# Attention and mixture of experts on one core: another order of work in the attention units, and x normalised on GpSimd

**Trace summary.** One profiled execution on the slowest core, in us unless ns is written; L12 is line 12 of the kernel. 1 busy time (PEld: TensorE's weight loads), 2 busy tenths in 40 slices (PEclk: granted clock), 3 DMA queues, 4 the chain that ended last, 5 costly groups with the idle time before them and its releaser, 6 DMA issues.

```text
span 888.3 us, 23991 instructions
## 1 busy us (share of the span) xinstructions
PE 800.3 (90%) x8812; PEld 525.2 (59%) x8812; DVE 581.3 (65%) x1245; ACT 408.6 (46%) x663; POOL 380.4 (43%) x559
## 2 busy tenths in 40 slices
PE   3778999988989999988799787999999999999996
PEld 2444555544555555554355455777777778755554
DVE  5766688877789888875656674444344344347777
ACT  3235566455556655564645341444444444443331
POOL 6242446667786655654242230111111111156773
PEclk9889999999999999999999899999999999999999
DMA  4654554545454444444122031222222222233643
GB/s 152 189 174 142 157 144 139 171 126 150 145 162 124 143 126 134 125 140 126 35 75 74 36 107 48 80 83 79 80 83 78 82 81 79 90 101 104 212 141 103
DMA packets 78036, 102.59 MB, mean 115 GB/s; under 512 B 15202, under 2 KB 59362, under 8 KB 77924
## 3 DMA queue, kind: packets, MB, share of 16 engines
q1 hardware_dynamic: 60412, 66.63, 26.1%
q0 software_dynamic: 9552, 26.10, 8.9%
q10 hardware_dynamic: 7960, 8.33, 3.2%
HBM read 62.35 MB, written 38.14 MB: 113 GB/s over the span
## 4 chain that ended last, share of the span: by engine, by line
PE 53%; DVE 19%; POOL 10%; issue 7%; ACT 5%; DMA 4%; ACTq 1%; DVEq 0%; SPq 0%; POOLq 0%
PE ps_st L1780 14%; PE ps_m L1804 8%; PE ps_st L1403 5%; DVE mx L938 4%; PE ps_m L1185 4%; PE ps_st L1045 4%; PE ps_m L1119 3%; POOL fwl L608 2%; PE ps_o L1095 2%; POOL expert_rows L1335 2%; POOL rb L633 2%; DMA arena<-ffn_dram 2%; PE ps_o L1414 2%; DVE qk L1647 2%; PE ps_o L1762 2%
## 5 line engine op out<-in xcount | busy, mean ns | idle before, releaser
L938 DVE TENSOR_REDUCE mx<-ps_st 128x4 f32<-128x1024 f32 x128 | 155.8, 1218 | 32.6 <-PE ps_st L1063 24.5
L760 ACT ACTIVATE p<-ps_st 128x1024 f32<-128x1024 f32 x128 | 131.2, 1025 | 89.5 <-PE ps_st L1079 83.2
L1780 PE MATMUL ps_st<-fwh,p 128*128 x568 | 138.7, 313 | 2.2 <-DVE p L1680 2.2
L1509 POOL DMA_DIRECT2D sorted_out<-p x71 | 38.6, 543 | 218.5 <-ACT p L1559 214.3
L1780 PE MATMUL ps_st<-fwl,p 128*128 x284 | 88.8, 313 | 0.0
L1335 POOL DMA_INDIRECT expert_rows<-hrow,slot x64 | 64.8, 1012 | 44.7 <-DVE slot L1326 29.1
L1045 PE MATMUL ps_st<-maskq,identb 64*64 64x512 bf16 x512 | 53.0, 404 | 23.7 <-DVE mx L938 19.4
L1780 PEld LDWEIGHTS ps_st<-fwh,p 128*128 128x128 f16 x568 | 55.6, 98 | 29.0 <-issue 2.9
L1045 PE MATMUL ps_st<-mb_k,identb 64*64 64x512 bf16 x256 | 51.9, 402 | 17.7 <-ACT p L760 16.6
L1517 POOL DMA_INDIRECT p<-sorted_out,xn x52 | 53.7, 1032 | 24.0 <-issue 12.8
L1690 DVE TENSOR_TENSOR qk<-ps_st,vx 128x352 f32<-128x352 f32 x35 | 18.4, 525 | 68.5 <-ACT vx L1545 66.3
(11 more groups left out here) (243 smaller groups left out, 2020.7 us busy)
## 6 DMA issues: line engine op xcount, KB each, us to landing
arena<-ffn_dram SPq DMA_DIRECT2D x20, 544.0 KB, 3.9
p<-expert_rows SPq DMA_DIRECT2D x71, 128.0 KB, 2.1
sorted_out<-p POOLq DMA_DIRECT2D x71, 128.0 KB, 2.0
qk_scratch<-arena SPq DMA_DIRECT2D x32, 256.0 KB, 2.8
qk<-qk_scratch SPq DMA_DIRECT2D x44, 128.0 KB, 3.0
xr<-x_dram SPq DMA_DIRECT2D x8, 512.0 KB, 4.7
arena<-ctx_dram SPq DMA_DIRECT2D x16, 256.0 KB, 3.3
hT_dram<-hT ACTq DMA_DIRECT2D x16, 256.0 KB, 2.2
```

The source lines that it names most:

```text
L760: eng.activation(expo[n % 4][:, :, :], ps_st[pair["T", n]][:, :].rearrange("p (h q) -> p h q", h=4), ACT.Exp, scale=SCALE).then_inc(s_e, 1)
L938: eng.tensor_reduce(mx[b % 2][:, qt, :].rearrange("p (h g j) -> p h g j", h=2, g=HG)[:, :, hg, :], ps_st[pair["S", 8 * b + n]][:, :].rearr ...
L1780: last = mm(o[:, 0:INTER], xgT[k % 2][:, xl, dc, :], (fwh, fwl)[wl][:, bass.ds(e, 1), w0 + dc * INTER:w0 + (dc + 1) * INTER], start=dc == ...
```

**Old kernel.**

- median of 3 runs: 886.84 us (886.67 to 889.48)
- profiled execution, own time: 890.14 us
- its span: 888.3 us
- TensorE busy: 800.3 us (90%)
- VectorE busy: 581.3 us (65%)
- ScalarE busy: 408.6 us (46%)
- GpSimd busy: 380.4 us (43%)

**Reference program.**

```python
def reference(x, ctx, mask, Wq, bq, Wk, bk, Wv, bv, Wo, bo, gate_w, gate_up, down, sh_gate, sh_up, sh_down, sh_w):
    # attention: x (16, 256, 256), 16 heads of 16; mask (1, 1, 256, 256)
    n = layernorm(x)
    q, k, v = heads(n @ Wq + bq), heads(ctx @ Wk + bk), heads(ctx @ Wv + bv)
    s = where(mask == 0, -1e9, q @ k.T / sqrt(16))
    x = x + merge(softmax(s) @ v) @ Wo + bo
    # ffn: 8 experts of 352, two per token, and a shared expert of 704
    h = layernorm(x).reshape(4096, 256)
    p = softmax(h @ gate_w.T)
    w = p * (the two largest of each row)
    y = sum over e of w[:, e] * ((silu(h @ gate_up[e, :352].T) * (h @ gate_up[e, 352:].T)) @ down[e].T)
    y += sigmoid(h @ sh_w.T) * ((silu(h @ sh_gate.T) * (h @ sh_up.T)) @ sh_down.T)
    return x + y
```

**Patch.** In each unit `values` is issued before `scores_t`. The router (`rt`) moves from slot 0 to slot 1 and its exponentials from 1 to 2; the residual of batches below 12 is taken a unit later on VectorE. The slots of most batches are computed two units after the router's logits, and the routing is done one of its three parts a unit. From batch 3 on x is normalised by GpSimd; its statistics are taken at 8b - 9. GpSimd issues the four scatters of a batch one at a time between its other work, and one low half of the weights goes to the next iteration. ScalarE's transfers of the shares and its rounding of the output come one to two steps sooner, the reciprocal ahead of the unit's other work. The sync queue stores the maxima before it loads weights.

```diff
--- before.py
+++ after.py
@@ -268,8 +268,8 @@
         order = []
 
 
-        slots = {"mt": 0, "rt": 0, "xt": 1, "ct": 2, "q": 3, "k": 4, "v": 5, "ht": 6, "o": 7, "hn": 2, "rh": 3, "lo": 4, "tw": 7,
-                 "ex": 1, "route": 5}
+        slots = {"mt": 0, "rt": 1, "xt": 1, "ct": 2, "q": 3, "k": 4, "v": 5, "ht": 6, "o": 7, "hn": 2, "rh": 3, "lo": 4, "tw": 7,
+                 "ex": 2, "route": 5}
         lag = {"mt": 2, "xt": 0, "ct": 0, "q": 0, "k": 0, "v": 0, "o": 4, "ht": 5, "rt": 6, "hn": 5, "rh": 5, "lo": 5, "tw": 5,
                "ex": 6, "route": 6}
         ITER = NB + 5
@@ -285,11 +285,15 @@
                 ("rt", 15): 159, ("ex", 15): 160, ("route", 15): 160, ("rk", NB): 161}
         when = {(kind, b): 8 * (b + lag[kind]) + slots[kind] for kind in slots for b in range(NB)}
         when.update(tail)
-        when.update({("nrm", b): 8 * b - 2 for b in range(3, NB)})
-        when.update({("stats", b): 8 * b - 13 for b in range(2, NB)})
-        when.update({("stats", 1): 1, ("nrm", 1): 3, ("xt", 1): 5, ("ct", 1): 6, ("q", 1): 7, ("k", 1): 7, ("v", 1): 10,
+        when.update({("stats", b): 8 * b - 9 for b in range(3, NB)})
+        when.update({("stats", 1): 1, ("stats", 2): 3, ("nrm", 1): 3, ("xt", 1): 5, ("ct", 1): 6, ("q", 1): 7, ("k", 1): 7, ("v", 1): 10,
                      ("nrm", 2): 12, ("xt", 2): 14, ("ct", 2): 15, ("q", 2): 16, ("k", 2): 17, ("v", 2): 18})
-        RING = ("mt", "rt", "xt", "ct", "q", "k", "v", "ht", "o", "rk")
+        RING = ("mt", "xt", "rt", "ct", "q", "k", "v", "ht", "o", "rk")
+
+        for b in range(NB):
+            when["res", b] = when["o", b] + (b < 12)
+            if 1 <= b < 13:
+                when["slots", b] = when["rt", b] + 2
 
         def uses(i, u):
 
@@ -476,14 +480,15 @@
                 eng.dma_start(aw32[:, :], ffn_in[e, :, part * STAGE:(part + 1) * STAGE]).then_inc(s_fw, 16)
 
             for i in range(ITER):
+                b = i - 2
+                if 0 <= b < NB:
+
+                    eng.wait_ge(s_nm, b + 1)
+                    eng.dma_start(m_scratch[b, :, :], nm[:, :]).then_inc(s_mw, 16)
                 if i != 1:
                     for j in due[i][0]:
                         load_half(j)
-                b = i - 2
                 if 0 <= b < NB:
-
-                    eng.wait_ge(s_nm, b + 1)
-                    eng.dma_start(m_scratch[b, :, :], nm[:, :]).then_inc(s_mw, 16)
                     eng.wait_ge(s_mw, 16 * (b + 1))
                     mv_ = m_scratch[b, :, :].rearrange("(h p) t -> h p t", h=2)
                     for hh in range(2):
@@ -608,9 +613,29 @@
                     last = eng.tensor_tensor(lo[:, cols], aw32[:, cols], hi[:, cols], ALU.subtract)
                 last.then_inc(s_awl, 1)
 
+            def normalise(b):
+                link(eng.tensor_tensor(rsa[:, :], rstd[b % 2][:, :], anyq[:, :], ALU.mult))
+                eng.wait_ge(s_xt, b)
+                if b >= 6:
+                    eng.wait_ge(s_rl, b - 5)
+                for tt in range(TT):
+                    last = eng.tensor_scalar(xn[:, tt, :], xr[:, TT * b + tt, :], mv[b % 2][:, tt, 0:1],
+                                             rsa[:, tt:tt + 1], ALU.subtract, ALU.mult)
+                last.then_inc(s_xn, 1)
+
+            def scattered(b, n):
+                if 0 <= b < NB:
+                    if n == 0:
+                        eng.wait_ge(s_rh, b + 1)
+                        eng.wait_ge(s_rl, b + 1)
+                        eng.wait_ge(moe.s_slot, b + 1)
+                    scatter_part(eng, moe, b, n, hrow[b % 3], expert_rows)
+
             for i in range(ITER):
                 if 2 <= i + 1 < NB:
                     power(i + 1)
+                if i and due[i - 1][0]:
+                    low_half((due[i - 1][1] or due[i - 1][0])[0])
                 b = i - 5
                 if 0 <= b < NB:
                     eng.wait_ge(s_st2, b + 1)
@@ -618,11 +643,6 @@
                         eng.wait_ge(s_hn, b - 1)
                     link(eng.tensor_scalar(fve[:, :], fmv[b % 2][:, :, 1], EPS, None, ALU.add))
                     eng.tensor_tensor(frstd[b % 2][:, :], fve[:, :], neghalf[:, :], ALU.pow).then_inc(s_pow2, 1)
-                b = i - 7
-                if 0 <= b < NB:
-                    eng.wait_ge(s_rh, b + 1)
-                    eng.wait_ge(s_rl, b + 1)
-                    scatter(eng, moe, b, hrow[b % 3], expert_rows)
                 b = i - 4
                 if 0 <= b < NB - LATE:
 
@@ -634,21 +654,25 @@
                     last.then_inc(s_n, 1)
                 for j in due[i][0]:
                     high_half(j)
+                scattered(i - 7, 0)
                 if 0 <= b < NB - LATE:
 
                     eng.wait_ge(s_onh, b + 1)
                     for g in range(HG):
                         last = eng.tensor_tensor(onl[:, g, :], rb[:, g * SEQ:(g + 1) * SEQ], onh[:, g, :], ALU.subtract)
                     last.then_inc(s_onl, 1)
-                for j in due[i][0]:
-                    low_half(j)
+                scattered(i - 7, 1)
+                if 3 <= i + 1 < NB:
+                    normalise(i + 1)
+                scattered(i - 7, 2)
+                if due[i][1]:
+                    low_half(due[i][0][0])
+                scattered(i - 7, 3)
                 for j in due[i][1]:
                     high_half(j)
-                    low_half(j)
             for b in range(ITER - 7, NB):
-                eng.wait_ge(s_rh, b + 1)
-                eng.wait_ge(s_rl, b + 1)
-                scatter(eng, moe, b, hrow[b % 3], expert_rows)
+                for n in range(TT * TOPK):
+                    scattered(b, n)
 
         @block.scalar
         def _(eng):
@@ -792,11 +816,11 @@
                     for b, step in dividing(i, u):
                         if step == 0 and b < NB - AWAY:
                             sums_across(eng, b)
+                        elif step == 2 and b < NB - AWAY:
+                            shares_out(eng, b)
                         elif step == 3 and b < NB - AWAY:
-                            shares_out(eng, b)
-                        elif step == 5 and b < NB - AWAY:
                             shares_in(eng, b)
-                        elif step == (8 if b < NB - 2 else 6 if b < NB - LATE else 7):
+                        elif step == (6 if NB - 2 <= b < NB - LATE else 7):
                             eng.wait_ge(s_n, b + 1)
                             if b:
                                 eng.wait_ge(s_o, b)
@@ -821,6 +845,8 @@
                 eng.wait_ge(s_x[b // 2], 16)
                 if b >= 2:
                     eng.wait_ge(s_pow, b - 1)
+                if b >= 5:
+                    eng.wait_ge(s_xn, b - 1)
                 for tt in range(TT):
                     last = eng.bn_stats(st6[:, tt, :], xr[:, TT * b + tt, :])
                 link(last)
@@ -834,13 +860,32 @@
                 link(eng.tensor_tensor(rsa[:, :], rstd[b % 2][:, :], anyq[:, :], ALU.mult))
                 if b:
                     eng.wait_ge(s_xt, b)
-                if b >= 6:
-                    eng.wait_ge(s_rl, b - 5)
                 for tt in range(TT):
                     last = eng.tensor_scalar(xn[:, tt, :], xr[:, TT * b + tt, :], mv[b % 2][:, tt, 0:1],
                                              rsa[:, tt:tt + 1], ALU.subtract, ALU.mult)
                 last.then_inc(s_xn, 1)
                 eng.wait_ge(s_xn, b + 1)
+
+            def residual(b):
+                eng.wait_ge(s_o, b + 1)
+                tiles = xr[:, TT * b:TT * b + TT, :]
+                eng.tensor_tensor(tiles, bank(("o", b))[:, :].rearrange("p (t d) -> p t d", t=TT), tiles,
+                                  ALU.add).then_inc(s_res, 1)
+                eng.wait_ge(s_res, b + 1)
+                eng.nop().then_inc(free(("o", b)), 1)
+                for tt in range(TT):
+                    last = eng.bn_stats(f6[:, tt, :], xr[:, TT * b + tt, :])
+                link(last)
+                if b >= 2:
+                    eng.wait_ge(s_pow2, b - 1)
+                for tt in range(TT):
+                    last = eng.bn_aggr(fmv[b % 2][:, tt, :], f6[:, tt, :])
+                link(last)
+                eng.nop().then_inc(s_st2, 1)
+
+            def reciprocals(b):
+                eng.wait_ge(s_dr, 16 * (b + 1))
+                eng.reciprocal(den[:, :], den[:, :]).then_inc(s_rc, 1)
 
             def shared_low(i, u):
 
@@ -904,6 +949,7 @@
                     if j % 2:
                         last.then_inc(moe.f_acc, 1)
 
+            routing = {}
             eng.memset(bhl[:, :], 0.0).then_inc(s_ones, 1)
             stats(0)
             eng.wait_ge(s_mi, 16)
@@ -938,6 +984,12 @@
                         eng.tensor_reduce(mx[b % 2][:, qt, :].rearrange("p (h g j) -> p h g j", h=2, g=HG)[:, :, hg, :],
                                           ps_st[pair["S", 8 * b + n]][:, :].rearrange("p (h j k) -> p h j k", h=2, j=2),
```

(66 more changed lines are left out.)

**Forecast.** The prediction took TensorE to set the pace from about 40 to 400 us; 10 us of its waits and about 1 us before 130 us should go, 886.8 - 11 = 876 us, range 866 to 886.

**Outcome.** Change in run time: +0.72%.

The changed kernel takes 895.76 us (median, 892.61 to 897.15, 10 runs) against 889.16 us of the kernel before timed beside it (885.96 to 894.09, 11 runs). The ratio is 1.0072, with a 95% interval of 1.0052 to 1.0092: slower by 0.7%. The profiled execution took 893.5 us with a span of 891.7 us; it is 2.3 us under its kernel's median, and the profiled one of before 1.0 us above its own, so the two traces differ by less (3.4 us) than the medians (6.6 us).

What follows compares the result with a forecast made beforehand.

Steps and rivals of the forecast that it cites:

- TensorE sets the pace between 40 and 400 us: From about 40 to 400 us TensorE sets the pace: a batch takes some 24.5 us, TensorE busy for most.
- GpSimd gets 1.8 us of work more a batch: On GpSimd: about 1.8 us a batch more, 0.79 us a tile, fits beside load up to 72 of 100 us.
- The strongest way to the other side: Normalised x from GpSimd late, TensorE waits about 1 us in each of 13 batches, about 893 us; chance of slower 0.13.
- The later residual, the spread routing and the scatters behind the shares: From 130 to 400 us, 10 of 21.7 us of TensorE's waits for maxima and exponentials should go.
- the forecast gain: Over the whole kernel: 10 us of waits from 130 to 400 us, and about 1 us before 130 us.
- Values ahead of the transposed scores: In TensorE's order: little effect or harm, as both wait for the same exponential and the next starts about 1 us later.

**Why the prediction was wrong.**

The main cause of the measured slowdown is the normalisation of x on GpSimd. Undone alone, it takes the changed kernel from 1.0072 (1.0052 to 1.0092) to 0.9995 (0.9975 to 1.0015) of the kernel before; done alone on the kernel before, it costs 1.56% (1.29 to 1.83), and 14.6 of the 15.0 us by which the two traces differ fall in the five batches in which GpSimd converts two halves of the expert weights: 144.7 us against 130.1, while the five batches behind them take 122.8 us in both. The other moves of the change, then, take back about half of what this one costs; which of them does was not tried. The changed kernel also loses 1.9 us in the five batches with one half, and that loss stays (2.3 us) with x back on VectorE, so it comes from the other moves. And one result is not explained: with the slots computed with the router's logits again, and x still normalised on GpSimd, the five batches with two halves took 130.3 us, as in the kernel before, but the next five took 127.9 us and the ratio stayed at 1.0082 (1.005 to 1.0113).

- *TensorE sets the pace between 40 and 400 us, and gains or losses are read from its waits.* Right for the batches with one half (24.6 us each). Wrong for the five with two (26.0 us each before): there GpSimd's list of work in order, with the waits for the loads of the weights inside it, already was the pace. In the kernel before, the chain of work that ended last runs there for over half of its time through GpSimd's instructions and for 13.6% through those loads. A 100 us stretch with an average over both kinds hid it. The idle time of TensorE read from the stretches adds up to 23.8 us, not 23.7.
- *GpSimd gets 1.8 us of work more a batch (x normalised there) on a load of up to 72 of 100 us, "so it still fits".* This is the step that failed. The term was mis-sized: the two tiles took 2 x 1.22 us there and the factor 0.2 us, 2.65 us in all, since the 0.79 us came from a product of two tiles and not from this operation. And the room was not there: GpSimd's idle time was waits that its order makes it sit out (3.6 us for the weights in the changed kernel's batch from 185 to 197 us, with the powers and the scaling by the shares behind it in the list). Done alone on the kernel before, the moved work made each of these batches 2.9 us longer.
- *The strongest way to the other side: the normalised x comes late, TensorE waits for it, 893 us.* The side and the time were near, but by luck, as the victim was another; nor does the number follow from its terms, since 13 waits of 1 us alone would give 900 us. It was not x that came late but the next thing in GpSimd's list, the power of the second variance, which VectorE waited for 3.1 us in front of a row maximum; TensorE then stood 3.6 us, and in another batch 3.2 us, and ran 4 us at the lower level of its clock after the first. With the power put ahead of the 2.67 us of low half in its way, the changed kernel took 889.74 us, ratio 1.003 (1.0006 to 1.0053): that order is about half of the loss.
- *The later residual, the spread routing and the scatters behind the shares take 10 of 21.7 us of waits.* The waits they were aimed at did go: VectorE's 12.6 us ahead of the residual fell out of the list, and with x normalised on VectorE again the longest wait for an exponential fell from 3.0 to 1.3 us. But TensorE's waits came back as many small ones: 22.5 us in all from 130 to 400 us in that kernel, and 17.8 us with the values behind the transposed scores as well, against 21.7 us before. So the most that this part gave there is 4 us, and this term of the sum failed too: with only the normalisation back on VectorE the kernel took 887.08 us against 887.6, where the forecast gain was 11 us. What it gave besides was in a place that was not looked at: from the fifteenth maxima to the last residual 104.4 to 106.6 us in the changed kernel and its variants against 111.0 us before (108.7 us with the normalisation on GpSimd alone). Which of the other moves does that was not tried.
- *Values ahead of the transposed scores do little or harm.* The runs agree. Beside the normalisation on GpSimd they make no difference (undone 1.0065, not undone 1.0072, intervals overlapping). With x back on VectorE, putting the values behind again takes the ratio from 0.9995 (0.9975 to 1.0015) to 0.9956 (0.9936 to 0.9976): 0.4%, with intervals that just touch and from two separate sets of runs, so likely and not settled. The waits for exponentials fell from 11.3 to 8.6 us with it. In both orders the product waits for the exponential that was last issued; behind the values the next exponential starts a product's time (1.06 us) later.

The Trainium skill bears on the failed step: its page "GPSIMD Engine Reference", section "Engine selection", names VectorE for elementwise work on a tile and warns off GpSimd. By that rule, the trace agrees: the tile that took VectorE 0.76 us took GpSimd 1.22 us, on the fuller list. The same line of the page calls operations with one tile input roughly line-rate on GpSimd; here the trace differs, since the normalisation has one tile input and took 1.22 us on GpSimd, against 0.76 us on VectorE and against 0.74 us for GpSimd's own product of two tiles of the same size, and the measurement decides.

**What to carry to other kernels.**

Before work goes to an engine that looks idle, lay out its list for the fullest iteration, waits included, and compare the length with the iteration: an average busy share hides the few iterations in which that engine is already the pace. Price the work by the same kind of instruction on the receiving engine. And when several moves come in one change, undo each alone: here one cost 0.8%, and the rest, without the order of the values, was worth 0.4% (0.2 to 0.6).

**What the runs showed of the hardware.**

- GpSimd took 1.22 us for a subtraction and multiplication by two per-partition numbers on 128x256 fp32, against 0.74 us for a product of two such tiles; VectorE took 0.55 to 0.76 us (means of three kernels) for the first of these.
- VectorE's subtraction of two fp16/fp32 tiles in SBUF (`hrow`, 128x512) takes 0.69 us where no GpSimd instruction runs beside it, and 0.80 us in the mean of the kernel before. In the changed kernel it took 1.75 us in the mean from 130 to 400 us, and a low half of GpSimd (`onl`) ran beside it each time. In one batch it took 2.03 us:

```profile
334.34 3.01 POOL L662 TENSOR_TENSOR onl<-rb,onh 128x256 f16<-128x256 f32 x4
```

```profile
334.80 2.03 DVE L1052 TENSOR_TENSOR hrow<-xn,hrow 128x512 f16<-128x512 f32 x1 [0.22 <-DVE arena L1035]
```

  With the normalisation back on VectorE it still took 1.89 us, and with the normalisation on GpSimd alone 0.77 us, so it comes from the output's low half, which the rest of the change puts beside it, and not from the moved normalisation. Over 10 batches that is 9.5 us of VectorE's time, of the 14.3 us that the normalisation took there before. In the batches with one half this subtraction is 4.9% of the chain of work that ended last (124.8 us), against 2.8% (122.8 us) before: by estimate 2.7 us more. Whether that is the 1.9 us lost there was not tried. The Trainium skill states it on the page "SBUF — State Buffer", section "Who interferes with whom": a VectorE instruction with two inputs in SBUF contends with a GpSimd instruction that reads SBUF. By that rule, the trace agrees: 2.03 us beside `onl`, 0.69 us alone.
- In the changed kernel, after a TensorE wait of 3.57 us, the granted clock was 0.50, its level of 1.2 GHz, from 199 to 203 us, and 1.00 from 206 to 220 us.
